# Keys and values projected at different times, and a new order of TensorE's work around the router

### What does this kernel compute?

```python
x = x + _L0_xattn_ref(ctx_1024, _layernorm(x), ...)      # state space scan, gated by norm(x)
x = x + _L0_ffn_ref(_layernorm(x), ...)                  # router, 8 experts, one shared expert
x = x + _L1_xattn_ref(_layernorm(x), ctx_1024, ...)      # attention, 32 heads of 8
x = x + _L1_ffn_ref(_layernorm(x), ...)                  # router, low-rank experts
# _L0_ffn_ref
logits = x @ router_w
expert_idx = jnp.argmax(logits, axis=-1)
score = jax.nn.sigmoid(jnp.max(logits, axis=-1))
shared = jax.nn.silu(x @ shared_gate_w) * (x @ shared_up_w) @ shared_down_w
# _L1_xattn_ref
k, v = jnp.split(ctx @ Wkv, 2, axis=-1)
```

### Which lines change?

Between scan and router only the keys are projected (`project_ctx(b, KEY_BANKS[b], 0)`); the values are projected by the same function behind the shared down products. Keys are copied by batch, two tiles in one copy of 128 x 512. All four batches are turned in line behind the key projections. The logits are turned right behind the router, ahead of the first shared product; three more shared halves stand between the ranks and the placing of the tokens. The shared products use six banks in place of four, and the wait for the last of them stands behind the first two turns of expert tiles. `sg` and `hid` get memory of their own, since `ctxT` is read later.

```diff
+KEY_BANKS = (0, 1, 4, 5)
+SHARED_BANKS = (0, 2, 4, 2)
...
-        sg = ctxT[:, 0:2 * F].rearrange("p (k f) -> p k f", k=2)
-        hid = ctxT[:, 2 * F:].rearrange("p (k f) -> p k f", k=2)
+        sg, hid = sb("sg", [P, 2, F]), sb("hid", [P, 2, F])
...
+            def project_ctx(b, bank, first):
+
+                for t in (2 * b, 2 * b + 1):
+                    ins = mm(ps[:, bank, (t % 2) * DM:(t % 2 + 1) * DM], ctxT[:, t * P:(t + 1) * P],
+                             kv_w[:, first:first + DM], start=(t % 2 == 0), stop=True, skip_group_check=True)
+                ins.then_inc(kv_done, 1)
+
             pe.wait_ge(att_w_loaded, 64)
-            for t in range(NT):
-                if t == 6:
+            for b in range(NB):
+                project_ctx(b, KEY_BANKS[b], 0)
+            for b in range(NB):
+                if b == 2:
                     pe.wait_ge(x1_done, 2)
-                    turn_xn(0, 0)
-                if t == 2:
-                    pe.wait_ge(x1_done, 1)
-                if t >= 4:
-                    pe.wait_ge(kv_copied, t - 3)
-                mm(ps[:, 4 + t % 4, :], ctxT[:, t * P:(t + 1) * P], kv_w[:], start=True, stop=True) \
-                    .then_inc(kv_done, 1)
-
-            for b in range(1, NB):
                 turn_xn(0, b)
             pe.wait_ge(shared_w_loaded, 48)
-            pe.wait_ge(kv_copied, NT)
+            pe.wait_ge(kv_copied, NB)
             for c in range(2):
                 router(0, router_w, c)
...
-                if j >= 2 and g == 0:
-                    pe.wait_ge(shared_hid, j - 1)
+                if j == 3 and g == 0:
+                    pe.wait_ge(shared_hid, 2)
...
+            turn_logits(1)
             shared_half(0, 0)
-            turn_logits(1)
-            shared_half(0, 1)
...
             ins.then_inc(rank_done, 1)
+            shared_half(0, 1)
             for g in range(2):
                 shared_half(1, g)
             pe.wait_ge(token_in_done, 1)
...
-            pe.wait_ge(shared_hid, 4)
             pe.wait_ge(tile_e_done, 1)
...
             turn_x(0)
             turn_x(1)
+            pe.wait_ge(shared_hid, 4)
             gate_up(0, e)
...
                 ins.then_inc(shared_down, 1)
+            for b in range(NB):
+                project_ctx(b, b, DM)
             pe.wait_ge(shared_added, 4)
...
-            for t in range(NT):
-                copy_kv(t)
-                if 1 <= t < 5:
-                    norm_rstd(0, t - 1)
-                if t == 5:
-                    copy_xnT(0, 0)
+            act.wait_ge(y_gated[0], 2)
+            act.wait_ge(y_gated[1], 2)
+            copy_keys(0)
+            copy_keys(1)
+            norm_rstd(0, 0)
+            copy_keys(2)
+            norm_rstd(0, 1)
+            copy_keys(3)
+            copy_xnT(0, 0)
+            norm_rstd(0, 2)
+            norm_rstd(0, 3)
             copy_xnT(0, 2)
...
-            for b in range(NB):
-                norm_rstd(1, b)
-                if b == 1:
-                    copy_xnT(1, 0)
+            copy_values(0)
+            copy_values(1)
+            norm_rstd(1, 0)
+            copy_values(2)
+            copy_values(3)
+            norm_rstd(1, 1)
+            copy_xnT(1, 0)
+            norm_rstd(1, 2)
+            norm_rstd(1, 3)
...
             multiply_shared(0)
+            multiply_shared(1)
             dve.wait_ge(token_placed, 1)
```

More of the change, by code:

```diff
@@ L557, in turn_xn @@
                 pe.wait_ge(xn_done, NB * r + b + 1)
+                if r == 0 and b < 2:
+                    pe.wait_ge(kv_copied, b + 1)
+                elif r == 1:
+                    pe.wait_ge(kv_copied, NB + b + 1)
                 for k in range(KT):
@@ L609, in shared_half @@
                 c, ft = j // 2, j % 2
-                if j >= 2 and g == 0:
-                    pe.wait_ge(shared_hid, j - 1)
+                if j == 3 and g == 0:
+                    pe.wait_ge(shared_hid, 2)
                 for k in range(KT):
-                    ins = mm(ps[:, 2 * (j % 2) + g, :], gu_w[:, NE, k, g * F + ft * P:g * F + (ft + 1) * P],
+                    ins = mm(ps[:, SHARED_BANKS[j] + g, :], gu_w[:, NE, k, g * F + ft * P:g * F + (ft + 1) * P],
                              xnT[:, k, c * HALF:(c + 1) * HALF], start=(k == 0), stop=(k == 1))
                 ins.then_inc(shared_gu, 1)
+            turn_logits(1)
             shared_half(0, 0)
-            turn_logits(1)
-            shared_half(0, 1)
             pe.wait_ge(onehot_done, 1)
@@ L1037, in copy_xnT, with copy_keys, copy_values @@
                     .then_inc(xnT_copied[0], 1)
[L1039 to L1044, removed]
-                    .then_inc(kv_copied, 1)
-            for t in range(NT):
-                copy_kv(t)
-                if 1 <= t < 5:
-                    norm_rstd(0, t - 1)
-                if t == 5:
-                    copy_xnT(0, 0)
+            def copy_keys(b):
+                act.wait_ge(kv_done, b + 1)
+                nc.scalar.copy(k_tok[:, 2 * b:2 * b + 2, :].rearrange("p t d -> p (t d)"), ps[:, KEY_BANKS[b], :]) \
+                    .then_inc(kv_copied, 1)
+            def copy_values(b):
+                act.wait_ge(kv_done, NB + b + 1)
+                nc.scalar.copy(v_tok[:, 8 * b:8 * b + 8, :].rearrange("p g (j c) -> p j g c", j=2),
+                               ps[:, b, :].rearrange("p (j g c) -> p j g c", j=2, g=8)).then_inc(kv_copied, 1)
+            act.wait_ge(y_gated[0], 2)
[9 more added lines that the diff above has]
+            norm_rstd(0, 3)
             copy_xnT(0, 2)
@@ L1062, in _ @@
                 act.wait_ge(shared_gu, 2 * j + 1)
-                nc.scalar.activation(silu_g[:, j, :], ps[:, 2 * (j % 2), :], ACT.Silu).then_inc(shared_silu, 1)
+                nc.scalar.activation(silu_g[:, j, :], ps[:, SHARED_BANKS[j], :], ACT.Silu).then_inc(shared_silu, 1)
             def silu_tile(s):
@@ L1337, in multiply_shared @@
                 dve.wait_ge(shared_silu, j + 1)
-                vec.tensor_tensor(hidT[:, j % 2, (j // 2) * HALF:(j // 2 + 1) * HALF], ps[:, 2 * (j % 2) + 1, :],
+                vec.tensor_tensor(hidT[:, j % 2, (j // 2) * HALF:(j // 2 + 1) * HALF], ps[:, SHARED_BANKS[j] + 1, :],
                                   silu_g[:, j, :], ALU.mult).then_inc(shared_hid, 1)
@@ L1381, in _ @@
             vec.tensor_scalar(tile_ei[:], tile_e[:], float(NE - 1), None, ALU.min).then_inc(tile_e_done, 1)
-            for j in range(1, 4):
+            for j in range(2, 4):
                 multiply_shared(j)
@@ L1627, in _ @@
             pool.wait_ge(trig_ready, 1)
-            pool.wait_ge(kv_copied, NT)
+            pool.wait_ge(kv_copied, NB)
             pool.wait_ge(y_turned, 2)
@@ L1661, in build_group @@
                 pl.tensor_tensor(part[1][:, 2:4].bitcast(F32R), key, part[0][:, 2:4], ALU.subtract).then_inc(built, 1)
+            pool.wait_ge(kv_copied, 2 * NB)
             def copy_values(i, k):
```

### Where does the old version spend its time?

One profiled execution on the slowest core, in us unless ns is written; L12 is line 12 of the kernel. 1 busy time (PEld: TensorE's weight loads), 2 busy tenths in 40 slices (PEclk: granted clock), 3 DMA queues, 4 the chain that ended last, 5 costly groups with the idle time before them and its releaser, 6 DMA issues.

```text
span 414.6 us, 7122 instructions
## 1 busy us (share of the span) xinstructions
PE 368.2 (89%) x2252; PEld 215.6 (52%) x2252; DVE 288.1 (70%) x509; ACT 245.6 (59%) x455; POOL 202.8 (49%) x335
## 2 busy tenths in 40 slices
PE   6766879979989987999994989999999999789997
PEld 2134435545535333566663755655565555464577
DVE  4799999978998372343338886778887777235545
ACT  3769987997883421222221237888888888634111
POOL 0016879967891057787650475755555552300000
PEclk9877989989999989999998866999999999999999
DMA  7235757875410033321115000000000000000002
GB/s 199 82 108 185 231 183 252 254 233 177 119 59 0 0 113 104 63 65 51 51 45 197 0 0 2 2 2 2 0 0 0 0 0 2 0 2 0 2 26 77
DMA packets 21547, 29.93 MB, mean 72 GB/s; under 512 B 4202, under 2 KB 12050, under 8 KB 21522
## 3 DMA queue, kind: packets, MB, share of 16 engines
q1 hardware_dynamic: 20082, 25.68, 19.8%
q0 software_dynamic: 1440, 3.93, 3.4%
HBM read 25.41 MB, written 4.19 MB: 71 GB/s over the span
## 4 chain that ended last, share of the span: by engine, by line
PE 62%; DVE 11%; POOL 11%; issue 9%; ACT 6%; DMA 1%; POOLq 0%; SPq 0%; ACTq 0%; DVEq 0%
PE ps L780 8%; PE ps L659 6%; POOL rot L1577 5%; PE ps L745 5%; POOL read L1577 5%; PE ps L733 4%; PE ps L766 4%; PE ps L756 3%; PE ps L613 3%; PE ps L868 3%; PE ps L892 3%; PE ps L677 3%; DVE stats L1167 2%; PE ps L576 2%; PE ps L702 2%
## 5 line engine op out<-in xcount | busy, mean ns | idle before, releaser
L1447 DVE TENSOR_REDUCE row_max<-ps 128x4 f32<-128x1024 f32 x64 | 78.0, 1221 | 22.6 <-PE ps L745 22.6
L1255 DVE TENSOR_TENSOR_SCAN state<-decay,ps 128x1024 f32<-128x1024 f32 x21 | 47.5, 2275 | 5.0 <-PE ps L498 4.4
L745 PE MATMUL ps<-turnedT 24*128 24x256 f32 x256 | 41.3, 366 | 1.6 <-DVE row_max L1447 0.7
L766 PE MATMUL ps<-queryT,turnedT 26*128 26x256 f32 x256 | 33.3, 336 | 4.4 <-ACT drive L1103 1.3
L983 ACT ACTIVATE gate_z<-rot,b_cols 128x256 f32<-128x256 f32 x84 | 35.6, 496 | 2.5 <-PE ps L498 2.5
L498 PE MATMUL ps<-consts,gate_z 128*128 128x128 f32 x168 | 23.9, 289 | 14.2 <-DVE state L1255 8.0
L1103 ACT ACTIVATE state<-ps 128x1024 f32<-128x1024 f32 x32 | 32.8, 1025 | 4.9 <-PE ps L766 3.7
L1103 ACT ACTIVATE drive<-ps 128x1024 f32<-128x1024 f32 x32 | 32.8, 1025 | 4.5 <-PE ps L766 3.5
L498 PEld LDWEIGHTS ps<-consts,gate_z 128*128 128x128 f32 x168 | 20.3, 149 | 26.1 <-ACT gate_z L983 16.0
L745 PEld LDWEIGHTS ps<-turnedT 24*128 24x128 f32 x256 | 22.3, 193 | 20.7 <-issue 9.8
L510 PE MATMUL ps<-read,consts 128*128 128x512 f32 x64 | 31.2, 611 | 1.2 <-POOL read L1577 1.2
(11 more groups left out here) (227 smaller groups left out, 833.3 us busy)
## 6 DMA issues: line engine op xcount, KB each, us to landing
c_rows<-bc_saved_rows SPq DMA_DIRECT2D x32, 256.0 KB, 4.0
gu_w<-in_gu_w SPq DMA_DIRECT2D x9, 512.0 KB, 4.9
drive<-bc_saved_rows SPq DMA_DIRECT2D x11, 256.0 KB, 4.8
down_w<-in_down_w SPq DMA_DIRECT2D x9, 256.0 KB, 5.5
x_tok<-in_x SPq DMA_DIRECT2D x1, 1024.0 KB, 6.2
scaled_rows<-decay SPq DMA_DIRECT2D x4, 256.0 KB, 2.3
read<-routed_rows SPq DMA_DIRECT2D x4, 256.0 KB, 3.9
out<-x_tok SPq DMA_DIRECT2D x8, 128.0 KB, 1.7
```

Of the source, the lines that this page charges most:

```text
L745: ins = mm(ps[:, ROW_BANKS[g], j * L:(j + 1) * L], rowsT[rows_of(g, SPLIT), k, j * P:(j + 1) * P], keysT[rows_of(g, SPLIT), k, :], start=T ...
L766: ins = mm(ps[:, 4 + g % 2, j * L:(j + 1) * L], keysT[rows_of(g, SPLIT + 2), k, j * P:(j + 1) * P], queryT[k % 2][rows_of(g, SPLIT + 2), : ...
L1255: vec.tensor_tensor_scan(into, decay_of[i % DECAYS], drive_ps[i % 2], 0.0, ALU.mult, ALU.add) \
L1447: vec.tensor_reduce(row_max[:, k % 2, :, 2 * pair:2 * pair + 2].rearrange("p j g -> p g j"), ps[:, ROW_BANKS[2 * pair]:ROW_BANKS[2 * pair] ...
```

### What were the times without the change?

| | us |
|---|---|
| median of 3 executions | 412.09 (411.49 to 417.1) |
| profiled execution, own time | 416.41 |
| its span | 414.6 |
| TensorE (PE) busy | 368.2 (89%) |
| VectorE (DVE) busy | 288.1 (70%) |
| ScalarE (ACT) busy | 245.6 (59%) |
| GpSimd (POOL) busy | 202.8 (49%) |
| chain that ended last | PE 62%, DVE 11%, POOL 11%, issue 9%, ACT 6% |

### What was predicted before the run?

The prediction took a TensorE and VectorE chain, from the last scan state through norm, router and sorting to the first expert tile, as the bound. Terms: 0.8 - 0.6 + 1.8 + 1.6 + 0.9 + 0.1 = 4.6 us less, 407.5 us, range 404.5 to 411.0.

### Did it help?

The edit saved 1.6% of the run time.

| | before | after |
|---|---|---|
| median of 20 executions each, us | 414.94 (410.83 to 418.98) | 409.63 (404.84 to 413.13) |
| ratio, 95% interval | | 0.9837 (0.9804 to 0.9871) |
| profiled execution, own time, us | 416.41 | 410.77 |
| its span, us | 414.6 | 408.9 |
| PE busy, us | 368.2 | 366.1 |

The kernel is 1.6% faster (1.3 to 2.0%), about 6.8 us. The two medians lie 5.3 us apart; the ratio leaves out the slowest executions of each kernel (more than 1.5% above its fastest: 4 of 20 before, 7 of 20 after), which is why it says a little more. The means of all 20 lie 6.2 us apart.

A forecast was written before the change was run, and what follows sets the result against it.

The forecast's parts named there:

- Router sooner: Before the router: it starts without waiting for the value copies, which end last; 0.8 us gained.
- The wait at the placing: Three shared products fill TensorE's wait for the sorted tokens: 1.8 us gained; idling during the logits' copy costs about 0.6.
- The fallen clock behind the wait: Stretch behind the wait for sorted tokens, at a granted clock of 0.57 before: its slowdown goes, 1.6 us gained.
- The moved wait: Between shared products and first expert product: waiting behind the first turns hides about 0.9 of 2.7 us.
- Values for free: Behind the shared down products: value projections fall into TensorE's wait for VectorE's second norm and cost nothing.
- The queries: After the values: these may keep the clock up for the queries, which ran at 0.50; counted as 0.1 us.
- The way to a slower kernel: TensorE falls to half clock before the router through first shared products: 5.5 us doubled, 413.0 us; slower by over 2%: 0.04.

### Why was the prediction right in direction, and where its terms were off?

The main cause of the measured 1.6% is the new order of TensorE's work around the sorting of tokens, not the smaller projection ahead of the router. The order turns the logits ahead of the first product of the shared expert, lets three of that expert's eight half products (halves) and not two run while VectorE sorts, and waits later for VectorE's last product. With the order alone, and keys and values still projected together, the kernel took 0.9904 of the time before and the stretch from the last gating product to the first expert product fell from 40.57 to 35.62 us; with the split of keys and values alone it took 0.9955, and the stretch fell to 39.87.

The forecast was 407.5 us from 412.09, 4.6 us less or 1.1%; measured were 1.6%, about 6.8 us, and a median of 409.63 us. The 412.09 was a median of 3 executions; that of 20 is 414.94, so the forecast time lies 2.1 us too low although its gain was too small. Step by step, with the kernel before against an execution of the whole change whose router ran at full clock:

| step | forecast, us | measured, us |
|---|---|---|
| router starts sooner without the value copies | 0.8 | 14.83 to 14.13: 0.70 |
| halves fill the wait at the placing, less TensorE's idle time while the logits are copied | 1.8 - 0.6 = 1.2 | 1.81 |
| products behind the wait no longer at a fallen clock | 1.6 | 8.83 to 7.11: 1.72 |
| wait for the last product behind the first turns | 0.9 | 2.75 to 1.31: 1.44 |
| queries | 0.1 | -0.6 to 2.1 |

The 1.81 us are the stretch from the router's start to the start of the last four halves, 14.16 us before and 12.35 after. The four measured terms ahead of the queries give 5.67 us where the forecast has 4.5. That the forecast still came out near is in part luck: a fall of the clock before the router, which the sum counts at nothing, took 2.6 us of it back in the first trace of the whole change and 1.1 us in the trace with the wait put back.

- **Router sooner.** The router was to start without waiting for copies of the values. Right in an execution at full clock, with 0.70 us. In the first trace after the change only 0.12 us were left of it, and the router's products took 5.66 us in place of 3.59.
- **The wait at the placing.** Three halves were to fill TensorE's wait for the sorted tokens. Right in kind, mis-sized by half: 1.81 us in place of 1.2. The idle time itself was sized right, 1.63 us at the placing and 0.24 behind it. Turning the logits cost 0.48 us more than before and not 0.6, with 0.32 us of idle time, since the logits of the first four tiles are turned while ScalarE copies the second part. The rest, 0.4 us, is time that the four halves ahead of the placing and the placing itself took less in the new order (7.41 to 7.12 us and 0.35 to 0.22 us, waits taken out). Two halves stood in the wait before, so the change adds one: with two in it again, and the rest of the change in place, TensorE stood idle 1.30 us and the stretch grew by 1.41 us.
- **The fallen clock behind the wait.** Without the wait, the four halves behind it were to run at full clock. Right. In the kernel before the clock stayed at its upper level, 2.4 GHz, through 2.20 us with 0.36 us of work, and the 3.80 us behind them ran at a mean granted clock of 0.57, mostly the lower level of 1.2 GHz. With the old order and only the keys ahead of the router the same four halves took 8.83 us again, behind an idle time of 1.61 us. In the six traces with the new order, two of them with one piece of it put back, they took 7.11 us each, also in the one with an idle time of 1.30 us. So the traces speak for the order as a whole; that the third half is what holds the clock is not shown.
- **The moved wait.** The wait for VectorE's last shared product went behind the first two turns of expert tiles. This term too was too small: 0.9 us was counted, and putting the wait back cost 1.45 us (2.76 against 1.31 us from the last half to the first expert product). The first turns need nothing of VectorE's last product, so the 1 us from its end to the first turn (159.10 to 160.12 with the wait put back) is hidden, and the turn too; only the copies of the turned tile still follow that product on VectorE.
- **Values for free.** The values were to be projected in time in which TensorE waits anyway. Right: they run in 3.62 us while VectorE takes the norm, and the first turn of the second norm comes 4.9 us after the shared down products, where it came 4.8 us after them before.
- **The queries.** Counted as 0.1 us, which no row could size. With the values ahead of them the first batch's queries took 1.89 us in three traces, at full clock, and 3.38 to 3.62 us in three others, at or near half clock; before they took 3.62. Where they ran at full clock the stretch from the shared down products to the attention took 25.04 to 25.06 us against 27.15 before. The gain is there in some executions. The kernel with the order alone, without the values there, had 2.88 us, so the traces do not show that the values alone decide.
- **The way to a slower kernel.** TensorE's clock was feared to fall while it waits between the turns. It did, in two of five traces of the same work up to the router: turns at 1.94 us in place of 1.28, router at 5.66 and at 4.17 us in place of 3.59. It cost 2.64 us in the worse of them, not 5.5, because the clock was back at its upper level by the shared products, and it did not turn the sign. In the two traces with keys and values projected together ahead of the router, and in the one with products put into the idle time between the turns, the router took 3.59 us; three traces are too few to tie the fall to that idle time.

That the clock falls in one execution and not in the next is what the Trainium skill leads one to expect: "TensorE: Matmul & The Clock Gate", section "What's actually happening", says that the default is the lower level, that activity releases it, and that the hardware's watch does not start anew with the kernel. These traces agree: equal idle times of 0.91 and 1.00 us ahead of the turns, and 3.59 us for the router in three executions, 4.17 and 5.66 in the others. Why it fell in just these two is not shown.

What stays open: at full clock the stretch from the last gating product to the first expert product gives 5.7 us, in the first trace 3.0 us, and how often each happens over many executions was not counted. The mean granted clock over a whole execution goes with the time: of the 20 executions after the change, the three at 0.966 took 405.2 to 405.6 us and the one at 0.938 took 413.1, but this figure does not say where in the kernel the clock fell. Turning the logits sooner and the two more banks for the shared products were not measured by themselves. The 1.85 us by which the last gating product, ahead of everything that was changed, comes sooner in the first trace are not shown to be the change's: nothing was altered ahead of it, the kernel with the order alone, which has the memory layout of before, started it at 121.92 (123.60 before), and kernels with one and the same program up to there at 120.47 and 122.05 on one chip and at 123.66 on another.

### What carries over to other kernels?

Where one engine must wait for a chain of small steps on another, hold back independent work for exactly that wait; it pays twice where the idle time also lets the clock fall (idle 1.6 us and 1.7 us of slow products behind it, here). A wait belongs at the first instruction that needs it: moved behind two turns that did not need it, it hid 1.45 us. What is taken off an engine that idles afterwards in the same stretch is worth only the wait that ended last, 0.7 us here for half the projections, and in two of five traces a fall of the clock there took that and more away again.

### What did the runs show of the hardware that was not expected?

The same instructions, in the same order and with the same waits, got either clock level on TensorE: the last two turns took 1.28 us or 1.94 us and the router 3.59, 4.17 or 5.66 us, in five executions with one program up to the router; 3.59 and 4.17 us were measured on one chip. Executions of one program in the unaltered first part also lay 1.6 us apart on one chip (last gating product at 120.47 and 122.05 us) and 3.2 us on two (120.47 and 123.66). A single trace is therefore no measure of a change of 2 us in such a kernel; the stretch around the change has to be compared over several traces, and the clock read beside it.
